# An attention kernel on eight cores: the value products of both batch elements behind each other in one slot

## The chip, the cores and the metric

The kernel runs on the 8 cores of one Trainium2 chip. Each core computes 8 of the 64 sequences by itself, with no exchange between cores. The metric is the device time in microseconds of the slowest core. The engines of a core are named as in the profile: PE (TensorE, the matrix engine; PEld is its weight loads), DVE (VectorE), ACT (ScalarE), POOL (GpSimd) and SP (SyncE, which here only starts DMAs).

## What is computed

The input is 64 sequences of 250 tokens with 128 channels. A convolution of signs with three taps, followed by a normalization, gives `h` with 248 tokens and 64 channels. To it are added an attention block and then a feed-forward block with eight experts, of which each token uses one. The change is in the attention block. For each of 8 heads with 8 channels:

```
h = tok(x)                                   # binary convolution, batch norm
q, k, v = split(layernorm(h) @ w_qkv.T + b)  # 8 heads of 8 channels
qgr, kgr = qr(q).Q, qr(k).Q
a = concat([q k^T * s, (q k^T)^2 * s, (qgr kgr^T)^2 * s])   # 24 maps
a = softmax(conv_w . batchnorm(a) + conv_b)  # 24 maps mixed to 8
h = h + (a @ v) @ w_proj.T + b_proj
h = h + experts(layernorm(h))
```

The change concerns `a @ v`: for each head, 248 x 248 probabilities times 248 x 8 values.

## The kernel before

A core takes its 8 sequences as 4 pairs of batch elements (p = 0 to 3; I call them first to last pair). The 8 heads of a pair are taken two at a time (`UH` = 2), which makes 4 units; a unit has 2 batch elements b and 2 halves t of the 248 query tokens, so 4 slots, and a pair has `NS` = 16 slots, s = 0 to 15, with `u, b, t = s // 4, s // 2 % 2, s % 2`. A running number S = 16 p + s counts them through. Every engine has its own in-order program, written out by hand as one function `slot(p, par, s, first, last)` per engine, and the engines meet only at semaphores. There is no scheduler: the order in the source is the order on the engine.

What happens in one slot S:

- PE computes the mixed scores of two heads in `scores` (line 998), first for head o = 0 and then for o = 1, each as nine matmuls in three triples: `fkh` with `Fh`, `fkl` with `Fh`, `fkh` with `Fl` (high and low parts of a split number, so that products keep float32 precision). The result lies in one of three PSUM banks; so slot S waits until the exponentials of slot S - 3 are done (`exp_done`). Between o = 0 and o = 1 stands the slot's task (`slot_task`): in slots 0 to 9 a projection for the next pair (`feature`; lines 945 and 946 for queries and keys, 957 for values, 951 for T_G1 to T_G3), and from slot 10 on (slot 5 in the last pair) `finish`, which turns and projects the output of the pair before (lines 976, 980, 984).
- DVE takes the row maxima (`row_max`, line 1786), ACT the exponentials (line 1282) into `prob`.
- PE turns the probabilities of slot S - 2 in `turn` (line 1013, four transposes into one bank), and ACT copies them to `probT` in `copy_turned` (line 1291), which counts `pt_ready`.
- Meanwhile DVE forms the mixed features of the next unit: `mixed` (line 1690, tile `fx`) from ACT's scaled part (line 1218), `high` (line 1699, the rounding cast to `Fh`), and the low part `Fl` = `fx` - `Fh`, five tiles of six on POOL (line 1495) and one on DVE (line 1706). PE waits for these at s % 4 == 0, since there a unit begins: for `hi_ready` ahead of the scores and for `lo_ready` ahead of the third triple (`Fl`). POOL also expands a small matrix for the next pair in slots 0 to 2 (`expand`, line 779, four instructions per slot; counted by `mb_ready`, for which PE waits at task T_G1 in slot 4). In slot 1 DVE also subtracts `qs` (line 1739).

The values: after 8 slots four heads (`OG` = 4, one "og") of both batch elements are turned. `values(G, S, og, b, par)` multiplies them with `vx`, the values of the tokens with a column of ones behind each head (so the softmax denominators come out with them). It issues 8 matmuls, for two halves mt of the key tokens and four heads j. Each writes 9 output rows, and the four heads are put at rows 0, 32, 64 and 96 of the array's output (`SLOT` = 32), all in one PSUM bank (`O_BANK`), b = 0 in its first 248 columns and b = 1 in the next. The profile has 16 records for these 8 float32 matmuls. When b = 1 is done, `o_ready` is counted, and ACT copies the bank out in slot 3 or 11 (`copy_out`). Before the change, b = 0 of heads 0 to 3 stands in slot 8 and b = 1 in slot 10; b = 0 of heads 4 to 7 stands in slot 0 of the next pair and b = 1 in slot 2. Each stands behind the slot's scores and ahead of its `turn`. `values` waits for `pt_ready` up to slot S - 3, and for b = 0 also for `oT_ready`, that the bank was copied out. The last og of the last pair stands in the epilogue.

Of the kernel before, what the change touches and what calls it, by code (L numbers as in the profile page):

```python
# [57 lines left out]
def audio_tower(nc, x, packs, out):  # L58
# [5 lines left out]
    with ExitStack() as ctx:  # L64
# [624 lines left out]
        def first_finish(last):  # L689

            return LAST_FINISH if last else FEATURES

        def slot_task(p, par, s, first, last, feature, finish):

            if s < FEATURES and not last:
                feature(task_base(p) + s, s, p + 1, 1 - par)
            k = s - first_finish(last)
            if not first and 0 <= k < FINISH:
                finish(task_base(p) + k + (0 if last else FEATURES), k, p - 1, 1 - par)
# [48 lines left out]
        with ExitStack() as st:  # L748
# [107 lines left out]
            with nc.Block() as block:  # L856
# [16 lines left out]
                def _(pe):  # L873
                    def turn_z2(g):

                        pe.wait_ge(z2_ready, g + 1)
                        if g == 0:

                            pe.wait_ge(side_free, task_base(NP - 1) + FINISH)
                        elif g == 1:  # L880

                            pe.wait_ge(exp_done, NS * NP - 1)
                        else:
                            pe.wait_ge(z2l_ready, g)
                        for t in range(2):
                            mm = pe.transpose(z2T(g)[:, t * NT:(t + 1) * NT],
                                              z2[:, g % 2, 2 * t:2 * t + 2, :].rearrange("p t c -> p (t c)"), ident[0:NT, 0:NT])
                        mm.then_inc(z2T_ready, 1)
# [99 lines left out]
                    def scores(p, s, par, o):  # L988

                        u, b, t = s // 4, s // 2 % 2, s % 2  # L990
                        dst = ps[0:NT, score_bank(NS * p + s), o * N:(o + 1) * N]
                        terms = [(F_, k_, ft) for F_, k_ in ((Fh, fkh), (Fh, fkl), (Fl, fkh)) for ft in range(FT)]
                        for n, (F_, k_, ft) in enumerate(terms):
                            if s % 4 == 0 and n == 2 * FT:

                                for on_pool, lo in lo_ready.items():
                                    pe.wait_ge(lo, lows(p, TILES * u + FT * (o + 1) - 1, on_pool))
                            mm = pe.matmul(dst, F_[:, u % 2, o, ft, b * N + t * NT:b * N + (t + 1) * NT],  # L998
                                           k_[:, par, ft, b * N:(b + 1) * N], start=n == 0, stop=n == len(terms) - 1)
                        return mm  # L1000

                    def turn(S, tb):

                        pe.wait_ge(exp_done, S + 1)
                        if S == NS * NP - 1:
                            pe.wait_ge(last_pt_ready, 1)
                        elif S:

                            pe.wait_ge(pt_ready, S)
                        for mt in range(2):  # L1010
                            for o in range(UH):
                                at = (UH * mt + o) * NT
                                mm = pe.transpose(ps[0:NT, T_BANK, at:at + NT],  # L1013
                                                  prob[:, tb, o, mt * NT:(mt + 1) * NT], ident[0:NT, 0:NT])
                        mm.then_inc(t_ready, 1)

                    def values(G, S, og, b, par):


                        pe.wait_ge(pt_ready, min(S + 1, NS * NP - 2))  # L1020
                        if S >= NS * NP - 2:
                            pe.wait_ge(last_pt_ready, S + 3 - NS * NP)
                        if b == 0:

                            pe.wait_ge(oT_ready, G)
                        for mt in range(2):
                            for j in range(OG):
                                mm = pe.matmul(ps[SLOT * j:SLOT * j + VW, O_BANK, b * N:(b + 1) * N],  # L1028
                                               vx[:, par, 2 * b + mt, OG * og + j, :], probT[:, b, mt, j, :],
                                               start=mt == 0, stop=mt == 1)  # L1030
                        if b == 1:
                            mm.then_inc(o_ready, 1)

                    def slot(p, par, s, first, last):
                        S = NS * p + s
                        u = s // 4
                        if s == 0:

                            pe.wait_ge(kl_ready, FT * p) if p else pe.wait_ge(rest_free, RESTS_TAKEN[R_K3])
                        if s % 4 == 0:  # L1040

                            pe.wait_ge(hi_ready, TILES * (UNITS * p + u) + FT)
                        if S >= SCORE_BANKS:

                            pe.wait_ge(exp_done, S - SCORE_BANKS + 1)
                        scores(p, s, par, 0)
                        turns_otok = not first and s == first_finish(last) + 2
                        if not turns_otok:
                            slot_task(p, par, s, first, last, feature, finish)
                        if s % 4 == 0:  # L1050
                            pe.wait_ge(hi_ready, TILES * (UNITS * p + u) + TILES)
                        if last and s == NS - 1:
                            turn_z2(0)
                        scores(p, s, par, 1).then_inc(l_ready, 1)
                        if turns_otok:
                            slot_task(p, par, s, first, last, feature, finish)
                        if s in (0, 2) and not first:
                            values(2 * p - 1, S - 3, 1, s // 2, 1 - par)
                        if s in (8, 10):
                            values(2 * p, S - 3, 0, (s - 8) // 2, par)  # L1060
                        if not (first and s < 2):
                            turn(S - 2, s % 2)

# [89 lines left out]
                    def epilogue():  # L1153
# [15 lines left out]
                        for g in range(NP):  # L1169
                            for k in range(4):  # L1170
# [5 lines left out]
                                if k == 2 and g + 2 < NP:  # L1176
                                    turn_z2(g + 2)

                    pairs(prologue, slot, epilogue)

                @block.scalar
# [927 lines left out]
```

## Time and profile before

| | |
|---|---|
| time before, three runs | 324.95 us median (323.84 to 325.69) |
| the profiled execution | 324.69 us, its slowest core (core 3) with a span of 322.9 us |
| spans of the eight cores | 320.9 to 322.9 us, mean granted clock 0.961 to 0.973 |
| PE busy | 295.3 us (91% of the span), 2496 matmul records |
| PEld, DVE, ACT, POOL busy | 258.1, 261.9, 220.4, 187.9 us |
| line 1028 (`values`) on PE | 256 records in 16 groups, 16.4 us busy, 374 ns for one |
| chain that ended last | PE 57%, DVE 19%, issue 9%, POOL 7%, ACT 5% |

The span has three parts: a prologue with loading, convolution and the first pair's features (to about 68 us), the 64 slots of the four pairs (to about 276 us), and an epilogue with the experts. All cores show the same pattern in the pairs, shifted by a microsecond or two. A row of the timeline has its start, its duration, the engine, the line and operation, the output tile and the inputs, the number of merged instructions, and in brackets for how long the engine sat idle before it and who ended that. Matmul ends are modelled and their records overlap, so the distances between starts are what one reads. A row that sums a window has the window, its length, and then busy time and number of instructions (x) for PE, PEld, DVE, ACT and POOL, the granted clock of PE, and the share and rate of the DMAs.

### The profile page before, as it was taken

How to read it: one execution, taken by the hardware profiler on the slowest of the kernel's cores; microseconds unless marked ns; L12 is line 12 of the kernel's file. 1: busy time of each engine (PE TensorE's matmuls, PEld its weight loads, DVE VectorE, ACT ScalarE, POOL GpSimd, SP SyncE). 2: the span in 40 equal slices, each digit the busy share in tenths (PEclk: the TensorE clock that was granted, in tenths of full speed). 3: DMA queues.
4: the chain of work that ended last, by engine and by line, in shares of the span. 5: the costliest groups of instructions: out<-in, count | busy, mean ns of one | idle time of the engine just before them, and what ended most of it. 6: DMA issues, size and time to landing. Idle time of an engine off the chain costs nothing.

```text
span 322.9 us, 6795 instructions; the slowest of 8 cores (320.9 to 322.9 us)
## 1 busy us (share of the span) xinstructions
PE 295.3 (91%) x2496; PEld 258.1 (80%) x2496; DVE 261.9 (81%) x604; ACT 220.4 (68%) x448; POOL 187.9 (58%) x227
## 2 busy tenths in 40 slices
PE   7779896988799999999999989999999999899990
PEld 2557563668698998898898889899799999699990
DVE  2555881499998999999999999899999882668885
ACT  3455644476878888787787878778788769838440
POOL 7552000079756588756676785647654753247895
PEclk9999567899999999999999999999999999999997
DMA  7723000000000000000000000000000000000003
GB/s 170 233 66 63 0 1 2 0 2 2 0 0 2 2 0 4 0 2 2 0 2 1 2 0 3 0 3 3 0 2 2 1 2 0 3 0 2 0 4 61
DMA packets 6517, 5.19 MB, mean 16 GB/s; under 512 B 4589, under 2 KB 5973, under 8 KB 6485
## 3 DMA queue, kind: packets, MB, share of 16 engines
q1 hardware_dynamic: 5753, 4.19, 5.1%
q10 hardware_dynamic: 732, 0.58, 0.7%
q8 instruction: 20, 0.33, 0.4%
q14 instruction: 12, 0.10, 0.1%
HBM read 3.24 MB, written 0.51 MB: 12 GB/s over the span
## 4 chain that ended last, share of the span: by engine, by line
PE 57%; DVE 19%; issue 9%; POOL 7%; ACT 5%; DMA 2%; ACTq 0%; DVEq 0%; POOLq 0%
PE ps L998 24%; PE ps L921 6%; PE ps L1013 6%; DVE fx L1690 5%; POOL Fl L1495 4%; PE ps L1028 4%; DVE Fh L1699 4%; PE ps L1075 2%; DVE nmax L1786 2%; DMA xt<-in_x 2%; PE ps L1067 1%; PE ps L918 1%; PE ps L945 1%; PE ps L976 1%; PE ps L946 1%
## 5 line engine op out<-in xcount | busy, mean ns | idle before, releaser
L1495 POOL TENSOR_TENSOR Fl<-fx,Fh 128x496 fp32r<-128x496 f32 x80 | 102.5, 1286 | 63.7 <-DVE Fh L1699 61.6
L998 PE MATMUL ps<-fkh,Fh 128*124 128x248 f32 x384 | 71.1, 294 | 1.2 <-ACT Fh L1358 0.8
L1690 DVE SCALAR_TENSOR_TENSOR fx<-fg,mix,ps 128x496 f32<-128x496 f32 x96 | 68.7, 720 | 0.7 <-ACT ps L1218 0.6
L998 PE MATMUL ps<-fkh,Fl 128*124 128x248 f32 x384 | 65.7, 279 | 3.7 <-POOL Fl L1495 3.4
L1218 ACT ACTIVATE ps<-fq,mix 128x496 f32<-128x496 f32 x96 | 65.4, 683 | 5.0 <-DVE mcl L1970 3.8
L998 PE MATMUL ps<-fkl,Fh 128*124 128x248 f32 x384 | 64.7, 277 | 0.0
L1282 ACT ACTIVATE prob<-ps,nmax 124x248 f32<-124x248 f32 x128 | 52.7, 466 | 12.0 <-DVE nmax L1786 11.8
L998 PEld LDWEIGHTS ps<-fkh,Fl 128*124 128x124 f32 x384 | 53.0, 185 | 5.2 <-POOL Fl L1495 4.8
L998 PEld LDWEIGHTS ps<-fkh,Fh 128*124 128x124 f32 x384 | 53.6, 186 | 3.8 <-ACT Fh L1358 1.2
L1291 ACT COPY probT<-ps 124x496 f32<-124x496 f32 x62 | 35.6, 573 | 29.5 <-PE ps L1013 28.9
L1699 DVE CAST Fh<-fx 128x496 fp32r<-128x496 f32 x90 | 55.6, 618 | 0.0
L998 PEld LDWEIGHTS ps<-fkl,Fh 128*124 128x124 f32 x384 | 52.9, 185 | 0.0
L1786 DVE TENSOR_REDUCE nmax<-ps 124x2 f32<-124x496 f32 x64 | 42.7, 667 | 10.5 <-PE ps L998 10.3
L1013 PE MATMUL ps<-masks,prob 124*124 124x124 f32 x256 | 38.5, 272 | 0.8 <-ACT probT L1291 0.8
L1013 PEld LDWEIGHTS ps<-masks,prob 124*124 124x124 f32 x256 | 28.2, 138 | 7.2 <-issue 6.4
L1028 PE MATMUL ps<-probT,vx 124*9 124x248 f32 x256 | 16.4, 374 | 0.4 <-DVE probT L1668 0.4
L1478 POOL TENSOR_TENSOR fg<-fg 124x256 f32<-124x256 f32 (+2 forms) x16 | 15.3, 956 | 0.6
L921 PE MATMUL ps<-wlh,Fl 128*124 128x264 f32 (+1 forms) x64 | 13.0, 284 | 0.0
L921 PE MATMUL ps<-wll,Fh 128*124 128x264 f32 (+1 forms) x64 | 12.9, 282 | 0.0
L921 PE MATMUL ps<-wlh,Fh 128*124 128x264 f32 (+1 forms) x64 | 12.9, 282 | 0.0
L1568 POOL TENSOR_TENSOR vx<-oT,late 124x256 f32<-124x256 f32 x1 | 0.7, 737 | 20.3 <-DVE mbl L779 20.3
L1633 DVE SCALAR_TENSOR_TENSOR fg<-late,pick,ps 124x512 f32<-124x512 f32 x16 | 12.0, 748 | 0.6
(266 smaller groups left out, 526.1 us busy)
## 6 DMA issues: line engine op xcount, KB each, us to landing
xt<-in_x SPq DMA_DIRECT2D x3, 224.0 KB, 6.1
late<-in_late SPq DMA_DIRECT2D x1, 644.0 KB, 10.3
oT<-in_wall SPq DMA_DIRECT2D x1, 520.0 KB, 10.8
zs<-zh SPq DMA_DIRECT2D x8, 62.0 KB, 2.1
zs<-zl SPq DMA_DIRECT2D x8, 62.0 KB, 2.1
out_dram<-h_all SPq DMA_DIRECT2D x4, 112.0 KB
wf<-in_wf SPq DMA_DIRECT2D x1, 416.0 KB, 8.8
weights<-in_weights SPq DMA_DIRECT2D x1, 256.0 KB, 7.4
```

The lines of the kernel that those rows point to most:

```text
L921: mm = pe.matmul(dst, hp[:, g % 2, c, at:at + NT], w_[:, c, lo:hi], start=False, stop=hp is hidh and w_ is wlh and c == 1)
L998: mm = pe.matmul(dst, F_[:, u % 2, o, ft, b * N + t * NT:b * N + (t + 1) * NT], k_[:, par, ft, b * N:(b + 1) * N], start=n == 0, stop=n == ...
L1013: mm = pe.transpose(ps[0:NT, T_BANK, at:at + NT], prob[:, tb, o, mt * NT:(mt + 1) * NT], ident[0:NT, 0:NT])
L1028: mm = pe.matmul(ps[SLOT * j:SLOT * j + VW, O_BANK, b * N:(b + 1) * N], vx[:, par, 2 * b + mt, OG * og + j, :], probT[:, b, mt, j, :], sta ...
L1218: nc.scalar.activation(part(n), fq[:, (par + shift) % 2, ft, :], ACT.Copy, scale=mix[:, 0, ft, head:head + 1]).then_inc(part_ready, 1)
L1282: ins = nc.scalar.activation(prob[:, sp_, o, :], ps[0:NT, score_bank(S), o * N:(o + 1) * N], ACT.Exp, bias=nmax[:, sp_, o:o + 1])
L1291: nc.scalar.copy(probT[:, b, :, j:j + UH, t * NT:(t + 1) * NT], ps[0:NT, T_BANK, 0:2 * UH * NT].rearrange("p (m o n) -> p m o n", m=2, o=U ...
L1478: gp.tensor_tensor(chosen[:, k, 0:m, 0:n], chosen[:, k, 0:m, 0:n], chosen[:, k, 0:m, n:2 * n], ALU.add).then_inc(halved, 1)
L1495: gp.tensor_tensor(Fl[:, u % 2, o, ft, :], fx[:, k % 4], Fh[:, u % 2, o, ft, :].bitcast(F32), ALU.subtract).then_inc(lo_ready[True], 1)
L1690: nv.scalar_tensor_tensor(out=fx[:, k % 4], in0=fg[:, (par + shift) % 2, ft, :], scalar=mix[:, 1, ft, head:head + 1], in1=part(n), op0=ALU ...
L1699: nv.tensor_copy(Fh[:, u % 2, o, ft, :], fx[:, k % 4]).then_inc(hi_ready, 1)
L1786: nv.tensor_reduce(nmax[:, sp_], ps[0:NT, score_bank(S), 0:PW].rearrange("p (o n) -> p o n", o=UH), AX.X, ALU.max, negate=True).then_inc(n ...
```

## The change

In `slot` of PE, the b = 0 group of `values` is taken out of slots 0 and 8 and put ahead of the b = 1 group in slots 2 and 10. That is seven groups: slot 8 of four pairs and slot 0 of three. `values` itself, the tiles, all other engines and the epilogue stay as they are. Since `values` is now called with an S two larger, the b = 0 group waits for a `pt_ready` that is two larger: the same count as the b = 1 group.

```diff
@@ slot(p, par, s, first, last) of PE @@
-                        if s in (0, 2) and not first:
-                            values(2 * p - 1, S - 3, 1, s // 2, 1 - par)
-                        if s in (8, 10):
-                            values(2 * p, S - 3, 0, (s - 8) // 2, par)
+                        if s == 2 and not first:
+                            for b in range(2):
+                                values(2 * p - 1, S - 3, 1, b, 1 - par)
+                        if s == 10:
+                            for b in range(2):
+                                values(2 * p, S - 3, 0, b, par)
                         if not (first and s < 2):
                             turn(S - 2, s % 2)
```

On PE, the end of slot 0 of the second pair and the beginning of slot 1 stand before the change as follows (998 scores, 1028 values, 1013 turn, 945 and 946 the task):

```order
L998 MATMUL ps<-fkh,Fl 124x248 x3
L1028 MATMUL ps<-probT,vx 9x248 x8
L1013 MATMUL ps<-masks,prob 124x124 x4
L998 MATMUL ps<-fkh,Fh 124x248 x3
L998 MATMUL ps<-fkl,Fh 124x248 x3
L998 MATMUL ps<-fkh,Fl 124x248 x3
L945 MATMUL ps<-zs,whi 128x496
```

After it, at the same place of PE:

```order
L998 MATMUL ps<-fkh,Fl 124x248 x3
L1013 MATMUL ps<-masks,prob 124x124 x4
L998 MATMUL ps<-fkh,Fh 124x248 x3
L998 MATMUL ps<-fkl,Fh 124x248 x3
L998 MATMUL ps<-fkh,Fl 124x248 x3
L945 MATMUL ps<-zs,whi 128x496
```

The turn follows the scores of slot 0 directly. The end of slot 2 of the same pair, on PE, before:

```order
L946 MATMUL ps<-zs,wlo 128x496
L998 MATMUL ps<-fkh,Fh 124x248 x3
L998 MATMUL ps<-fkl,Fh 124x248 x3
L998 MATMUL ps<-fkh,Fl 124x248 x3
L1028 MATMUL ps<-probT,vx 9x248 x8
L1013 MATMUL ps<-masks,prob 124x124 x4
```

And after:

```order
L946 MATMUL ps<-zs,wlo 128x496
L998 MATMUL ps<-fkh,Fh 124x248 x3
L998 MATMUL ps<-fkl,Fh 124x248 x3
L998 MATMUL ps<-fkh,Fl 124x248 x3
L1028 MATMUL ps<-probT,vx 9x248 x16
L1013 MATMUL ps<-masks,prob 124x124 x4
```

The 8 matmuls of b = 0 now stand directly ahead of the 8 of b = 1, and `turn` of slot 2 stands behind both.

## Rows read from the trace of the kernel before

**Rows 1.** Busy time by window, core 3; columns as told above.
```profile
68.00:123.00 55.00, 50.69 (x424) 46.39 (x424) 52.35 (x84) 42.95 (x85) 40.40 (x41) 1.00 0.00 1
123.00:176.00 53.00, 52.36 (x472) 48.23 (x471) 50.05 (x88) 43.03 (x89) 37.14 (x40) 1.00 0.01 2
...
230.00:276.00 46.00, 45.07 (x423) 41.74 (x421) 36.78 (x68) 35.38 (x75) 24.30 (x26) 1.00 0.00 1
```

**Rows 2.** PE's waits from 98 to 276 us: total, times, longest.
```profile
PE ps L998 <- POOL Fl L1495: 2.0, 5, 0.5
```

**Rows 3.** Timeline of PE: three of the places where it waited for POOL.
```profile
124.33 0.60 PE L998 MATMUL ps<-fkh,Fl 128*124 128x248 f32 x3 [0.39 <-POOL Fl L1495]
...
139.26 0.61 PE L998 MATMUL ps<-fkh,Fl 128*124 128x248 f32 x3 [0.24 <-POOL Fl L1495]
...
192.90 0.61 PE L998 MATMUL ps<-fkh,Fl 128*124 128x248 f32 x3 [0.54 <-POOL Fl L1495]
```

**Rows 4.** Timeline of DVE: where it waited for PE around the moved groups.
```profile
105.31 0.68 DVE L1786 TENSOR_REDUCE nmax<-ps 124x2 f32<-124x496 f32 x1 [0.31 <-PE ps L998]
...
111.38 0.67 DVE L1786 TENSOR_REDUCE nmax<-ps 124x2 f32<-124x496 f32 x1 [0.20 <-PE ps L998]
...
128.00 0.73 DVE L1735 SCALAR_TENSOR_TENSOR fq<-ps,late,qa 128x496 f32<-128x496 f32 x1 [0.20 <-PE ps L946]
...
161.62 0.26 DVE L1755 RECIPROCAL rden<-ps 124x16 f32<-124x16 f32 x1 [0.38 <-PE ps L976]
...
193.55 0.68 DVE L1786 TENSOR_REDUCE nmax<-ps 124x2 f32<-124x496 f32 x1 [0.43 <-PE ps L998]
```

**Rows 5.** DVE's waits from 98 to 276 us: total, times, longest.
```profile
DVE rden L1755 <- PE ps L976: 0.8, 2, 0.4
```

**Rows 6.** Timeline of PE: ends of slots 8 and 9, first pair.
```profile
100.72 0.50 PE L998 MATMUL ps<-fkh,Fl 128*124 128x248 f32 x3
101.15 1.02 PE L1028 MATMUL ps<-probT,vx 124*9 124x248 f32 x16
102.11 0.64 PE L1013 MATMUL ps<-masks,prob 124*124 124x124 f32 x4
102.51 0.58 PE L998 MATMUL ps<-fkh,Fh 128*124 128x248 f32 x3
...
104.76 0.52 PE L998 MATMUL ps<-fkh,Fl 128*124 128x248 f32 x3
105.11 0.59 PE L1013 MATMUL ps<-masks,prob 124*124 124x124 f32 x4
105.46 0.58 PE L998 MATMUL ps<-fkh,Fh 128*124 128x248 f32 x3
```

**Rows 7.** PE in windows of 0.04 us: last score matmul, first and last wave.
```profile
100.94 0.28 PE L998 MATMUL ps<-fkh,Fl 128*124 128x248 f32 x1
101.15 0.40 PE L1028 MATMUL ps<-probT,vx 124*9 124x248 f32 x4
...
101.78 0.39 PE L1028 MATMUL ps<-probT,vx 124*9 124x248 f32 x4
```

**Rows 8.** Last pair: ACT's copy in slot 1, PE's values in slot 2.
```profile
235.17 0.57 ACT L1291 COPY probT<-ps 124x496 f32<-124x496 f32 x1
...
237.14 1.02 PE L1028 MATMUL ps<-probT,vx 124*9 124x248 f32 x16
```

**Rows 9.** DVE's subtraction for qs, POOL's first expansion, second and third pair.
```profile
127.48 0.57 POOL L779 TENSOR_TENSOR mbh<-mch,masks 128x128 fp32r<-128x128 f32 x1
128.76 1.29 DVE L1739 TENSOR_TENSOR qs<-qa,qs 64x496 fp32r<-64x496 f32 x1
...
181.32 0.58 POOL L779 TENSOR_TENSOR mbh<-mch,masks 128x128 fp32r<-128x128 f32 x1
182.32 1.58 DVE L1739 TENSOR_TENSOR qs<-qa,qs 64x496 fp32r<-64x496 f32 x1
```

**Rows 10.** DVE's cast of Fh: duration ns min/median/max, first and last start.
```profile
L1699 DVE CAST Fh<-fx x90: 403/478/1462, 73.4 to 264.5; 128x496 fp32r<-128x496 f32 x90
```

## The prediction

> **What bounds the kernel now.** I read the busy times by stage first, then PE's order of work, then who ends the waits. A pair of batch elements is 16 slots; the four pairs fill about 68 to 276 us of the span. In the second pair PE is busy 52.36 of 53.00 us and in the last 45.07 of 46.00, at a granted clock of 1.00, while DVE has 50.05 and 36.78 [rows 1]. So PE sets the pace, but in the first three pairs DVE is almost as full, and a microsecond taken from PE counts only where DVE (and POOL behind it) doesn't set the next meeting point. The waits show where that is. PE waits for POOL's low halves at L1495 in 5 places, 2.0 us in all [rows 2]: at slot 0 of each pair (124.33) and at slot 4 (139.26 and 192.90) [rows 3]. DVE waits for PE in slot 9 (105.31, 0.31 us), slot 11 (111.38, 0.20; 161.62, 0.38), once in slot 1 (128.00, 0.20), and after the third pair's slots 0 to 3 only at 193.55 [rows 4]. Between 161.62 and 193.55 it waits for PE nowhere: that stretch runs at DVE's pace, and whatever PE gains inside it, it loses again at 192.90.
>
> **What is moved.** Seven groups of `values` (batch element b = 0, 8 matmuls, 16 records each) leave slot 8 of four pairs and slot 0 of three, and stand in slot 10 and slot 2 ahead of the b = 1 group. Nothing is added or left out; no DMA, ScalarE, VectorE or GpSimd instruction moves, and the two groups of the epilogue stay apart.
>
> What does one group cost PE? In slot 9, which has none, PE goes from the start of the last score triple (104.76) over `turn` (105.11) to the next scores (105.46) in 0.70 us. In slot 8, with a group, the same way is 100.72, 101.15, 102.11, 102.51: 1.79 us [rows 6]. The group costs 1.79 - 0.70 = **1.09 us**. Its inside is smaller. The 16 records start in four waves of four; the first wave starts at 101.15 and the last at 101.78, so a wave takes 0.63 / 3 = 0.21 us [rows 6, 7]. Four waves are 0.84 us. The remaining 0.25 us is paid once per entry and exit: 0.21 instead of 0.12 us from the last score matmul to the first wave, 0.33 instead of 0.21 us from the last wave to `turn` (102.11 - 101.78), and 0.40 instead of 0.35 us for `turn` itself. Two groups behind each other should cost 1.09 + 0.84 instead of 2 x 1.09: **0.25 us saved in each of seven places**.
>
> The Trainium skill says that changing the tiling mode of the array (not merely the tile) drains TensorE (TensorEngine Tiling (Array Packing), Key Properties). The 0.33 against 0.21 us after the last wave [rows 6, 7] agrees with it; a group alone does not tell a drain on the mode from one on the exchange of b, and by that page the exchange of b would be free and the saving the 0.25 us above.
>
> No row shows the seam between b = 0 and b = 1. Bounds: if it streams, 0.25 us is saved; if it costs what an entry and exit cost, 0. Below nothing it can't fall, since a seam dearer than leaving and entering the mode has no reason here. I take 0.25: the seam also holds a wait, but one already met, and `turn`, which carries two met waits, follows the last score matmul at its ordinary step (three matmuls in 104.76 to 105.11, then `turn`) [rows 6].
>
> **Does the moved group wait for more?** Its `pt_ready` count is now that of slot S - 3 with S two larger: the copy that ScalarE makes in slot 1. In the last pair that copy ends at 235.17 + 0.57 = 235.74, and the group starts at 237.14, or 1.09 earlier (236.05) once slot 0 is lighter [rows 8]. It is met with 0.3 us to spare. `oT_ready` was met two slots before. The b = 0 result is read only by the copy-out in slots 3 and 11, which waits for b = 1 anyway. `turn` of slots 0 and 8 comes 1.09 us sooner, that of slots 2 and 10 0.25 us sooner: nothing on PE but the b = 0 group comes later, and it has no reader that comes before b = 1.
>
> **Where the saving arrives.** (a) Slot 10 of pairs 1, 2 and 3: DVE waits for PE in slot 11 (0.20, 0.38 and, since the two such waits sum to 0.8, the like in the third pair) [rows 4, 5], so DVE, POOL and ScalarE all move by 0.25, and the meeting at slot 0 of the next pair moves with them: 3 x 0.25 = 0.75. (b) Slot 2 of the second and third pair: PE reaches slot 4 0.25 us earlier, but POOL's tile there decides (139.26, 192.90) [rows 3]. Covered by POOL: 0. (c) Slots 2 and 10 of the last pair: PE waits nowhere behind them until the epilogue: 2 x 0.25 = 0.50. Sum **1.25 us**.
>
> Besides, DVE gets work sooner in slots 1 and 9. Slot 9's 0.31 us is given back in slot 11, where PE is again later. Slot 1's 0.20 us could bring POOL forward and so shorten the wait at 139.26, which would return up to 0.20 us. I count 0. Right behind stands VectorE's subtraction for qs (L1739). It started 1.28 and 1.00 us after POOL's first expansion (L779 at 127.48 and 181.32) and took 1.29 and 1.58 us, ending 2.57 and 2.58 us after it both times [rows 9]: its end hangs on POOL, not on its own start. The Trainium skill says that VectorE and GpSimd hold their shared port pair as an exclusive lock, and whoever starts first has it for one instruction (SBUF — State Buffer, on the shared port pair). By that rule an earlier start would get the port an operation earlier, and the sum would be 1.45 us; the two rows speak for 1.25.
>
> The profiled execution took 324.69 us with a span of 322.9, and the median of the three runs is 324.95, 0.26 above. 324.69 - 1.25 = 323.44 on the profile's scale; on that of the median 324.95 - 1.25 = **323.7 us**, a gain of 0.38%.
>
> **Rivals.**
> 1. *All seven count.* If POOL comes forward in slots 1 to 4 (the 0.20 us above, in the second pair, and something like it in the third), up to 7 x 0.25 + 0.20 = 1.95 us: 323.0 us. For it: DVE's wait at 128.00. Against it: DVE waits for nothing in those slots of the third pair, and the row pair of L1739.
> 2. *The change doesn't do what it says.* The seam drains as an exit and entry do, or the stretches up to slot 0 are DVE's own so far that its start in slot 11 doesn't carry: 324.7 to 325.0 us. For it: no row shows the seam, and DVE has 50.05 of 53 us [rows 1]. Against: DVE's idle in slot 11 is ended by PE [rows 4, 5].
> 3. *Slower: casts that run into POOL.* DVE's cast of Fh (L1699) takes 0.40 us at best and 1.46 at worst, 0.48 in the middle of 90 [rows 10], and lies between POOL's tiles. DVE now arrives up to 0.31 us earlier in slots 9 and 1 but not in the others, so its phase against POOL changes. A cast pushed from the best to the worst costs 1.06 us where DVE sets the pace. From the second such cast on (1.25 / 1.06) the gain is gone; four of them, one per pair, make 4.24 - 1.25 = +3.0: 327.9 us. Against it: POOL's tile starts only after DVE's cast, so the two find the same phase again within a slot, and every pair shows almost the same times.
>
> **How the numbers follow.** Forecast (1.25 us) 0.60; rival 1 0.15; rival 2 0.17; rival 3 0.08. 0.5% is about what a measurement of this kernel can tell from no change: 1.62 us, that is below 323.33 or above 326.57 us. The forecast lies 0.4 us on the near side of that, and medians of three runs, themselves between 323.84 and 325.69, may fall across it in three of ten such cases: 0.18; with most of rival 1 (0.13) faster is 0.31. Slower is rival 3, 0.08. The rest is 0.61. The range reaches from rival 1 with some scatter, 322.6, over rival 2 to 325.2; rival 3 and the scatter are left out. Signs are the same for the forecast and rival 1, so no second range is needed.
>
> **What would show it.** In the profile of the changed kernel: 32 records in eight waves 0.21 us apart, first wave to `turn` about 1.80 us instead of 2 x 0.96; from slot 8's scores straight to `turn`; slot-9 and slot-1 waits of DVE gone and those of slot 11 grown slightly; PE's waits at slot 0 as they were, and those at slot 4 longer by up to 0.25 us. A gap over 0.21 us between fourth and fifth wave would refute the step on the seam; slot-4 waits that don't grow would speak for rival 1; casts of L1699 whose mean over 90 rises would speak for rival 3.

## The result, and the profile after

| | before | changed | |
|---|---|---|---|
| median, 22 runs each on the same chips | 324.84 us | 323.05 us | 1.79 us less |
| range of the runs | 323.70 to 327.41 | 321.88 to 326.01 | |
| ratio | | 0.9952 | 95% interval 0.9931 to 0.9973 |
| profiled execution, span of its slowest core | 324.69 us, 322.9 | 322.87 us, 321.0 | |
| first to last row maximum, that core | 199.82 us | 198.02 us | 1.80 us less |

The change is 0.48% faster, just inside the 0.5% that I called no change, with an interval that excludes zero. The forecast of 323.7 us was 0.65 us too high; the range of 322.6 to 325.2 holds the result. In gains, 1.25 us were forecast and 1.79 measured. The measured time lies at rival 1's 323.0 us, not at the forecast.

The span of a core varies by some 2 us from core to core with its start: the first row maximum of the 64 slots starts 73 to 77 us after the first instruction. What the change touches lies between the first and the last row maximum. DVE's timeline gives it, here before and after:

```profile
75.87 0.66 DVE L1786 TENSOR_REDUCE nmax<-ps 124x2 f32<-124x496 f32 x1
...
275.69 0.68 DVE L1786 TENSOR_REDUCE nmax<-ps 124x2 f32<-124x496 f32 x1
```

```profile
76.00 0.66 DVE L1788 TENSOR_REDUCE nmax<-ps 124x2 f32<-124x496 f32 x1
...
274.02 0.68 DVE L1788 TENSOR_REDUCE nmax<-ps 124x2 f32<-124x496 f32 x1
```

275.69 - 75.87 = 199.82 us, and 274.02 - 76.00 = 198.02 us. I call this the **pair time**. Over the eight cores of a profile it agrees within 0.2 us before and 0.3 us changed, and within 0.4 us in every profile below whose cores keep the same clock, so it resolves tenths where whole runs scatter by a microsecond. Below, pair times are means of cores 0, 3 and 5 where nothing else is said: 199.87 before, 198.12 changed, 1.75 us less. On all eight cores it is 199.88, 198.07 and 1.81 us less.

The doubled group, in PE's timeline of the changed kernel (core 0, end of slot 10 of the first pair), is what [rows 6] showed for single groups:

```profile
106.25 0.50 PE L998 MATMUL ps<-fkh,Fl 128*124 128x248 f32 x3
106.68 1.86 PE L1028 MATMUL ps<-probT,vx 124*9 124x248 f32 x32
108.47 0.64 PE L1013 MATMUL ps<-masks,prob 124*124 124x124 f32 x4
108.87 0.58 PE L998 MATMUL ps<-fkh,Fh 128*124 128x248 f32 x3
```

From the first wave to `turn` it takes 108.47 - 106.68 = 1.79 us; the forecast was 1.80, and two single groups take 2 x 0.96. Windows of 0.04 us show the waves, as [rows 7] did:

```profile
106.68 0.40 PE L1028 MATMUL ps<-probT,vx 124*9 124x248 f32 x4
...
107.31 0.60 PE L1028 MATMUL ps<-probT,vx 124*9 124x248 f32 x8
...
107.52 0.60 PE L1028 MATMUL ps<-probT,vx 124*9 124x248 f32 x8
...
108.15 0.39 PE L1028 MATMUL ps<-probT,vx 124*9 124x248 f32 x4
```

The fourth wave starts at 107.31, the fifth at 107.52: the seam costs the ordinary 0.21 us. The whole way from 106.25 to 108.87 is 2.62 us, less 0.70 for the score triple and `turn` it is 1.92, against 2 x 1.09 = 2.18. One junction saves **0.26 us**.

Where did 7 x 0.26 = 1.82 us arrive? The start of a slot's row maximum, counted from the first one, tells it:

| row maximum of | before (core 3) | changed (core 0) | gained so far |
|---|---|---|---|
| first pair, slot 11 | 35.51 | 35.21 | 0.30 |
| second pair, slot 4 | 64.04 | 63.56 | 0.48 |
| second pair, slot 11 | 86.91 | 86.05 | 0.86 |
| third pair, slot 4 | 117.68 | 116.81 | 0.87 |
| third pair, slot 11 | 140.57 | 139.31 | 1.26 |
| last pair, slot 4 | 168.16 | 166.69 | 1.47 |
| last pair, slot 11 | 189.04 | 187.26 | 1.78 |
| last pair, slot 15 | 199.82 | 198.02 | 1.80 |

So the third pair's slot 2 gave nothing, as forecast. The second pair's slot 2 gave about 0.20 us where I had counted 0, and slot 10 of the second and third pair 0.38 and 0.39 where I had counted 0.25. That the total comes to seven times 0.26 is chance: one of the seven gave nothing, and two gave more than a junction saves.

PE's waits of the changed kernel at the places of [rows 3], and one that is new (PE's timeline, core 0):

```profile
138.91 0.61 PE L998 MATMUL ps<-fkh,Fl 128*124 128x248 f32 x3 [0.36 <-POOL Fl L1497]
...
178.77 0.49 PE L945 MATMUL ps<-zs,whi 128*128 128x496 f32 x1 [0.57 <-ACT qa L1239]
...
192.16 0.60 PE L998 MATMUL ps<-fkh,Fl 128*124 128x248 f32 x3 [0.55 <-POOL Fl L1497]
```

In slot 1 of the third pair PE now comes to the next pair's projection before ACT has emptied its bank, and waits 0.57 us. That is part of the 1.09 us taken out of slot 0, and costs nothing, since PE has to wait for DVE and POOL in slots 3 and 4 anyway.

DVE's waits of [rows 4] at the same places, now:

```profile
104.87 0.66 DVE L1788 TENSOR_REDUCE nmax<-ps 124x2 f32<-124x496 f32 x1
...
111.21 0.68 DVE L1788 TENSOR_REDUCE nmax<-ps 124x2 f32<-124x496 f32 x1 [0.50 <-PE ps L998]
...
161.01 0.26 DVE L1757 RECIPROCAL rden<-ps 124x16 f32<-124x16 f32 x1 [0.72 <-PE ps L976]
...
192.81 0.68 DVE L1788 TENSOR_REDUCE nmax<-ps 124x2 f32<-124x496 f32 x1 [0.42 <-PE ps L998]
```

The wait in slot 9 (0.31) is gone, and those in slot 11 have grown from 0.20 to 0.50 and from 0.38 to 0.72. DVE runs ahead for two slots and then waits for PE again.

### The profile page after: what moved, and what is told of

Its sections match the earlier page's. It is cut to its first block, busy times and chain, and to the rows that moved or that the text cites. A ratio compares the mean times of both kernels' runs of the same rounds, so it can differ in the third digit from the quotient of the medians.

```text
span 321.0 us, 6795 instructions; the slowest of 8 cores (319.2 to 321.0 us)
## 1 busy us (share of the span) xinstructions
PE 293.5 (91%) x2496; PEld 258.6 (81%) x2496; DVE 260.6 (81%) x604; ACT 220.8 (69%) x448; POOL 187.8 (58%) x227
## 4 chain that ended last, share of the span: by engine, by line
PE 56%; DVE 19%; issue 9%; POOL 7%; ACT 5%; DMA 2%; ACTq 0%; DVEq 0%; POOLq 0%
PE ps L998 24%; PE ps L921 6%; PE ps L1013 6%; DVE fx L1692 5%; DVE Fh L1701 4%; POOL Fl L1497 4%; PE ps L1028 3%; PE ps L1077 3%; DVE nmax L1788 2%; DMA xt<-in_x 2%; PE ps L1069 1%; PE ps L918 1%; PE ps L976 1%; PE ps L945 1%; PE ps L951 1%
## 5 line engine op out<-in xcount | busy, mean ns | idle before, releaser
L1028 PE MATMUL ps<-probT,vx 124*9 124x248 f32 x256 | 15.1, 373 | 0.4 <-DVE probT L1670 0.4
```

## Experiments

The theory (A): a junction of two groups saves an entry and an exit, and the places that PE paces pass it on. The rival (B): what counts is that slots 0 and 8 became lighter, so that DVE and ACT get their work earlier; that the groups touch is incidental.

**One half of the change: slot 8 to slot 10 only.**

```diff
                         if s in (0, 2) and not first:
                             values(2 * p - 1, S - 3, 1, s // 2, 1 - par)
-                        if s in (8, 10):
-                            values(2 * p, S - 3, 0, (s - 8) // 2, par)
+                        if s == 10:
+                            for b in range(2):
+                                values(2 * p, S - 3, 0, b, par)
```

> Only the four moves from slot 8 to slot 10 are made; b = 0 stays in slot 0. Theory A (each pair of groups put together saves one entry and exit, 0.27 us, and slot 11 passes it on, with 0.12 us more in the second and third pair where a cast of DVE no longer falls on POOL's work): 4 x 0.27 + 2 x 0.12 = 1.3 us below the kernel before, ratio 0.9960; first wave to turn in slot 10 1.79 us. Rival B (the gain comes from the lighter slots 0 and 8, which let DVE and ACT run ahead, not from adjacency): about four sevenths of the whole 1.8 us, 1.0 us, and it should appear also where the two groups don't touch (run e3_apart).

Measured: ratio 0.9951 (0.9931 to 0.9970), 322.64 against 324.59 us. The interval takes in the expected 0.9960 and doesn't separate it from the whole change. The pair time does: 198.50 us, 1.37 us less than before. On core 3 slot 11's row maximum has gained 0.29, 0.69 and 1.11 us in the first three pairs: 0.40 and 0.42 us for the second and third pair's junctions, much as in the changed kernel.

**The other half: slot 0 to slot 2 only.**

```diff
-                        if s in (0, 2) and not first:
-                            values(2 * p - 1, S - 3, 1, s // 2, 1 - par)
+                        if s == 2 and not first:
+                            for b in range(2):
+                                values(2 * p - 1, S - 3, 1, b, 1 - par)
                         if s in (8, 10):
                             values(2 * p, S - 3, 0, (s - 8) // 2, par)
```

> Only the three moves from slot 0 to slot 2 are made; b = 0 stays in slot 8. Theory A: in the last pair 0.27 us, in the second 0.20 us (POOL's tile before slot 4 meets DVE's cast no more), in the third nothing, since PE waits for POOL in slot 4: 0.47 us, ratio 0.9985, together with e1_only_slot10 the whole 1.8 us. Theory of the record (only the last pair counts): 0.25 us. Rival B: three sevenths of 1.8, 0.8 us.

Measured: ratio 0.9986 (0.9963 to 1.0009), 324.22 us. The pair time is 199.40 us, 0.47 us less than before. The two halves sum to 1.84 us, the whole was 1.75: they add within the scatter of the pair times.

**Moved, but not touching.** Both groups stand in slots 2 and 10, with `turn` between them.

```diff
-                        if s in (0, 2) and not first:
-                            values(2 * p - 1, S - 3, 1, s // 2, 1 - par)
-                        if s in (8, 10):
-                            values(2 * p, S - 3, 0, (s - 8) // 2, par)
+                        if s == 2 and not first:
+                            values(2 * p - 1, S - 3, 1, 0, 1 - par)
+                        if s == 10:
+                            values(2 * p, S - 3, 0, 0, par)
                         if not (first and s < 2):
                             turn(S - 2, s % 2)
+                        if s == 2 and not first:
+                            values(2 * p - 1, S - 3, 1, 1, 1 - par)
+                        if s == 10:
+                            values(2 * p, S - 3, 0, 1, par)
```

> Both groups stand in slots 2 and 10 as in the changed kernel, but turn stands between them, so each pays its own entry and exit. Theory A: PE needs the same time as before, 1.09 us per group; 0 to 0.2 us below the kernel before, ratio 0.999 to 1.000. Rival B (moving, not adjacency): about 1.8 us below it, ratio 0.9945.

Measured: ratio 0.9991 (0.9973 to 1.0009), 324.51 us; pair time 199.77 us, 0.10 less than before. That decides between A and B. PE's timeline (core 0, slot 10 of the first pair):

```profile
104.86 0.51 PE L998 MATMUL ps<-fkh,Fl 128*124 128x248 f32 x3
105.29 1.02 PE L1028 MATMUL ps<-probT,vx 124*9 124x248 f32 x16
106.25 0.64 PE L1013 MATMUL ps<-masks,prob 124*124 124x124 f32 x4
106.82 1.02 PE L1028 MATMUL ps<-probT,vx 124*9 124x248 f32 x16
107.77 0.61 PE L998 MATMUL ps<-fkh,Fh 128*124 128x248 f32 x3
```

From 104.86 to 107.77 it takes 2.91 us, less 0.70: 2.21 for two groups, 1.10 each. The groups are two slots nearer than before and as dear as before.

**The opposite dose.** On the kernel before, the b = 0 group is cut into its two halves mt, in slots 0 and 1, or 8 and 9. `values` takes the halves that it is to issue as a further argument (its own lines are left out here).

```diff
-                        if s in (0, 2) and not first:
-                            values(2 * p - 1, S - 3, 1, s // 2, 1 - par)
-                        if s in (8, 10):
-                            values(2 * p, S - 3, 0, (s - 8) // 2, par)
+                        if s in (0, 1) and not first:
+                            values(2 * p - 1, NS * p - 3, 1, 0, 1 - par, (s,))
+                        if s in (8, 9):
+                            values(2 * p, NS * p + 5, 0, 0, par, (s - 8,))
+                        if s == 2 and not first:
+                            values(2 * p - 1, S - 3, 1, 1, 1 - par)
+                        if s == 10:
+                            values(2 * p, S - 3, 0, 1, par)
```

> The opposite dose on the kernel before: the b = 0 group is cut into its two halves mt, the first in slot 0 or 8, the second in slot 1 or 9, so that seven entries and exits are added where the change takes seven away. Theory A: 0.25 to 0.27 us each; those of slots 8 and 9 (four) and of the last pair's slot 0 count, those before slot 4 of the second and third pair are covered by POOL: 5 x 0.26 = 1.3 us slower than before, ratio 1.004, at most 7 x 0.27 = 1.9 us. Rival B: the work only moves half a microsecond later; no difference.

Measured: ratio 1.0020 (1.0008 to 1.0031), 325.27 us; pair time 200.71 us, 0.84 more than before. The sign is A's, the size is two thirds of the 1.3 us that I expected. PE's timeline of one half group (core 0, slot 8 of the first pair):

```profile
99.33 0.50 PE L998 MATMUL ps<-fkh,Fl 128*124 128x248 f32 x3
99.77 0.61 PE L1028 MATMUL ps<-probT,vx 124*9 124x248 f32 x8
100.30 0.64 PE L1013 MATMUL ps<-masks,prob 124*124 124x124 f32 x4
100.71 0.58 PE L998 MATMUL ps<-fkh,Fh 128*124 128x248 f32 x3
```

A half costs 100.71 - 99.33 - 0.70 = 0.68 us, two halves 1.36 against 1.09 for a whole group: PE pays 0.27 us for each cut, as expected. On core 0 slot 11's row maximum stands 0.29 us later than before (core 3) in the first pair, 0.19 in the second, 0.38 in the third, and 0.86 in the last. The first and the last pair passed on three cuts at 0.27; the second and third pair, four cuts, passed on 0.1 us in all. Those in slots 8 and 9 there passed on 0.13 and 0.16 us (means of eight cores): the cast of DVE ahead of slot 11's row maximum took 0.41 us in both pairs where it had taken 0.73 and 0.74. The third pair's cut in slots 0 and 1 passed on nothing, and of the second pair's 0.26 us, 0.2 us were regained by slot 8: PE's wait for POOL in slot 4 is gone there. So a shift in either direction can end in a shorter cast or wait.

**What POOL holds back in slot 4.** PE's waits at 139.26 and 192.90 [rows 3] end with a low tile that stands in POOL's queue behind slot 2's expansions. On the changed kernel the third expansion (four instructions) is done in slot 1. The constant that POOL writes in slot 2 (a memset for task T_Q3) then also has to wait for POOL's last low tile.

```diff
-                        if s < 3 and not last:
-                            expand(p + 1, s)
+                        if s < 2 and not last:
+                            for third in ((0,), (1, 2))[s]:
+                                expand(p + 1, third)
@@ feature of POOL, k == T_Q3 @@
                                 pool.wait_ge(mb_ready, q)
+                                pool.wait_ge(lo_ready[True], lows(q - 1, tile_stepped(T_Q3) - 1, True))
```

> The changed kernel, with POOL's third expansion (four instructions of L779, 1.7 us) done in slot 1 behind the second instead of in slot 2, so that the low tile for which PE waits in slot 4 is no longer behind it. If POOL's queue sets slot 4: PE's waits there (0.35 and 0.54 us in the first pair, 0.36 in the second, 0.55 in the third) shrink or go, up to 1.8 us below the changed kernel, 321.3 us. Rival: DVE sets the pace there (it waits nowhere in slots 0 to 3), and the low tile can't come before DVE's cast; the expansions in slot 1 push POOL's next low tiles back by some 0.3 us: no gain, or 0.3 us per pair slower.

Measured: ratio 0.9936 (0.9895 to 0.9978), 322.60 us with 324.73 before. The pair time of cores 0, 3 and 5 was 196.14 us, 2.0 less than the changed kernel's; yet the run gained little on it. So I ran it again beside the changed kernel, and once alone on the kernel before.

> The changed kernel once more, as the yardstick of this call: 1.8 us below the kernel before, ratio 0.9945 to 0.9955; first to last row maximum in the pairs 198.0 to 198.2 us.

Measured: ratio 0.9964 (0.9933 to 0.9995), 323.83 us with 325.19 before; pair time 198.09 us.

> The changed kernel with the early expansions once more (the kernel of e4_expand_early), now beside e6_changed_again on the same chip. By its first profile the pairs took 196.1 us from the first to the last row maximum, 2.0 less than the changed kernel, so 2.0 us below e6_changed_again and 3.7 below the kernel before, ratio about 0.9885. Rival: the epilogue or the loading at the start gives the gain back, ratio 0.993 as in its first, few runs.

Measured: ratio 0.9913 (0.9877 to 0.9948), 322.73 us: 1.1 us below the changed kernel, not 2.0.

> The kernel before with the early expansions alone, the value products left in slots 0, 2, 8 and 10. If the two gains add: 2.0 us below the kernel before, pairs 197.8 us, ratio 0.994. If POOL's wait in slot 4 was what swallowed the change's saving in slot 2 of the third pair, they more than add: this run gains 1.6 to 1.75 us, and the 0.27 us of the third pair's slot 2 appears only in e7_expand_again.

Measured: ratio 0.9982 (0.9946 to 1.0019), 324.89 us. Both yardsticks show how far whole runs scatter: ratios of 0.9945 to 0.9955 and, further below, 0.9945 to 0.9965 were expected of the changed kernel, and 0.9964 and 0.9924 came out, while its pair times were as expected. In these two runs the times didn't follow the gains that I expected, because the cores of one execution fell apart. Here are their pair times, parted by PE's clock behind slot 3 of the first pair:

| | cores that kept the clock | cores that lost it |
|---|---|---|
| expansions alone, on the kernel before | six: 198.02 to 198.15 | two: 201.08, 201.11 |
| with the change, second time | four: 196.16 to 196.22 | three: 199.28 to 199.31; one 197.79 |
| with the change, first time | six: 196.08 to 196.25 | two: 199.34, 199.36 |

The cores that kept the clock tell whether the gains add. The expansions alone take them from 199.88 to 198.07 us (1.81 less), the change on top to 196.19 (another 1.88, where it gave 1.81 by itself). The second pair's slot 2 now gives its 0.27 us. The third pair's, of which I expected the same, still gives nothing (0.92 us between the two kernels before it and 0.93 behind it), though PE's waits for POOL in slot 4 are gone from both pairs.

The time of a run is that of its slowest core. Of the second time with the change, core 0 lost and core 5 kept: PE's busy time, number of instructions and granted clock in stretches of 4 us, first core 0 and then core 5:

```profile
78.00:82.00 4.00, 1.79 (x16) 1.00 0.00 0
82.00:86.00 4.00, 3.94 (x19) 0.52 0.00 0
86.00:90.00 4.00, 4.00 (x25) 0.63 0.00 0
90.00:94.00 4.00, 4.00 (x38) 1.00 0.00 0
```

```profile
79.40:83.40 4.00, 3.05 (x25) 1.00 0.01 4
83.40:87.40 4.00, 3.95 (x35) 1.00 0.00 0
```

PE's timeline of the same core 0 shows what stood before the fall, and the same place in the kernel before follows it:

```profile
79.29 0.51 PE L998 MATMUL ps<-fkh,Fl 128*124 128x248 f32 x3
82.06 0.36 PE L957 MATMUL ps<-whi,zs 128*124 128x64 f32 x1 [2.26 <-DVE fq L1739]
...
84.43 0.82 PE L998 MATMUL ps<-fkl,Fh 128*124 128x248 f32 x3
85.05 0.82 PE L998 MATMUL ps<-fkh,Fl 128*124 128x248 f32 x3
```

```profile
82.92 0.30 PE L957 MATMUL ps<-whi,zs 128*124 128x64 f32 x1 [1.46 <-DVE fq L1735]
```

In slot 3 of the first pair PE waited 2.26 us for DVE's product instead of 1.46, then stood at about half clock: the triples follow each other in 0.62 us (84.43 to 85.05) where [rows 6] shows 0.35. A granted clock near 0.5 is the lower of two levels, 1.2 of 2.4 GHz. It lasted from 82 to about 89 us, and cost this core 3.1 us. The wait grew by 0.80 us because of three DVE instructions beside POOL's expansions. The subtraction for qs, which [rows 9] show bound to them, took 1.96 us instead of 1.59 with four more of them in slot 1. The low tile and the cast behind it took 0.90 and 0.61 us instead of 0.67 and 0.41. The first of the three (DVE's timeline, core 0):

```profile
76.58 1.96 DVE L1743 TENSOR_TENSOR qs<-qa,qs 64x496 fp32r<-64x496 f32 x1
```

It ends within the seventh expansion of POOL's row of twelve, the one that takes 0.83 us where its neighbours take 0.40:

```profile
77.97 0.83 POOL L779 TENSOR_TENSOR mbh<-mch,masks 128x128 fp32r<-128x128 f32 x1
```

The Trainium skill says that a TensorE which sits idle too long has its clock throttled, and that it takes steady work to bring it back (TensorE: Matmul & The Clock Gate, Part 1). A fall behind a wait agrees with that in kind, but here the same wait had it on some cores and not on others. In this execution all four cores with that wait (0, 3, 6 and 7) fell in the first pair, core 3 a little later and for less. The other four had their half clock already in slots 0 and 1 (core 5: 0.50 from 75 to 77 us), which cost them little, and came through slot 3 with waits of 0.98 to 1.01 us at full clock. With the expansions alone, core 0 waited 2.27 us in the same place and kept its clock, and core 3 waited 2.26 us and lost it.

Nor is the fall new. In the kernel before, cores 4, 5 and 6 lost the clock behind the ordinary wait. Core 4, PE's wait and then two stretches behind it:

```profile
81.06 0.29 PE L957 MATMUL ps<-whi,zs 128*124 128x64 f32 x1 [1.45 <-DVE fq L1735]
```

```profile
82.00:84.00 2.00, 2.00 (x12) 0.51 0.00 0
84.00:86.00 2.00, 2.00 (x14) 0.64 0.00 0
```

From 86 us on the clock is 1.00 again, and the three cores have pair times of 199.94 to 199.97 us against 199.78 to 199.91 for the others: it cost 0.1 us. So the early expansions didn't bring the fall, they made it longer and dear: on the seven cores that lost 3.0 to 3.2 us the low level lasted until 88 to 90 us.

What parts the cores is when PE goes on behind that wait, counted from the core's own first instruction. In the twelve profiles, the cores with a wait of 1.43 to 1.46 us at line 957 fell if PE went on at 81.44 us or before, and kept the clock if it went on at 81.63 or later. With a wait of 2.25 to 2.27 us the two bounds are 82.91 and 82.98. No run here varies that moment by itself or shows why it matters.

**The same, without the first pair.** If the first pair's slot 3 is what spoils it, the expansions may stay there as they were.

```diff
-                        if s < 2 and not last:
-                            for third in ((0,), (1, 2))[s]:
+                        if s < 3 and not last:
+                            for third in ((s,) if first else ((0,), (1, 2), ())[s]):
                                 expand(p + 1, third)
```

> The changed kernel with the early expansions in the second and third pair's slots alone; in the first pair they stay in slots 0 to 2. In e7_expand_again and e4_expand_early two to three of the eight cores lost 3.1 us in slots 3 to 8 of the first pair, where PE ran at half clock (0.52 and 0.63 granted) after a wait for DVE in slot 3, and the slowest core sets the time. If that is what ate the gain: no core drops its clock there, the pairs take 196.8 us on all cores (1.3 less than the changed kernel, 0.6 to 0.65 for each of the two pairs), and the run is 3.0 us below the kernel before, ratio 0.991. Rival: the drop comes with any shift of the pairs, and shows at another place; ratio 0.995.

Measured: **321.76 us with 325.04 before, ratio 0.9907 (0.9875 to 0.9939)**. The pair times of the eight cores are 196.78 to 196.98 us, where 196.8 was expected, and no core's span stands out (318.2 to 319.6). That no core would drop its clock there didn't hold: core 1 waited 1.46 us and stood at 0.50 from 82 to 84 us, as cores of the kernel before do, and has the 196.98.

> The changed kernel as yardstick on the same chip: pairs 198.0 to 198.2 us on every core, ratio 0.9945 to 0.9965 against the kernel before.

Measured beside it: 323.19 us, ratio 0.9924 (0.9888 to 0.9959), pair times 197.97 to 198.21 us. So the version with earlier expansions in two pairs beats the changed kernel by 1.4 us in runs and 1.2 us in pair time (196.87 against 198.07, eight cores), and the kernel before by 3.3 us. The intervals of the two ratios overlap; it is the pair times that part them.

## Why the prediction was right, and where it was off

- **Cost of a group, and of a junction.** 1.09 us and 0.25 us were worked out from starts alone. The changed kernel shows 0.26, the two groups that don't touch 1.10 each, and a further cut costs 0.27. The seam that no row showed streams at 0.21 us. This step held.
- **The moved group waits for nothing.** Held for the group. But "nothing on PE comes later" looked only at what follows the groups. Taking 1.09 us out of slot 0 also brought PE to a task whose bank ACT had not emptied (0.57 us in the third pair). It was hidden by the waits for DVE and POOL that follow in slots 3 and 4.
- **The third pair's slot 2 is covered by POOL.** The number held: 0.87 us gained before it, 0.87 behind it. The reason held only in part. PE's wait for the low tile in slot 4 did not grow by 0.25 us (0.54 before, 0.55 now), since PE had lost 0.57 us to ACT in slot 1. What shrank was a wait for POOL's expansion at the task ahead of it, which the prediction leaves out (first line below, kernel before). And with the expansions moved, slot 4 has no wait for POOL, yet slot 2 gives nothing: PE waits in slot 3 for DVE's product, 0.78 us with the expansions alone (core 0) and 0.23 us with the change on top (core 5, second line). So DVE's own pace, which the prediction named for this stretch, covers slot 2 even without POOL.

```profile
190.95 0.38 PE L951 MATMUL ps<-qs,mbh 128*128 128x248 f32 x1 [0.34 <-POOL mbl L779]
```

```profile
185.44 0.29 PE L957 MATMUL ps<-whi,zs 128*124 128x64 f32 x1 [0.23 <-DVE fq L1739]
```

- **The second pair's slot 2 gives 0.** This step failed, by 0.20 us. I had named the possible 0.20 us and ruled it out with qs. The qs part was right: DVE's row maximum in slot 1 came at 129.94, with 0.27 us gained as one slot before. The gain came two slots later. In slot 3 DVE no longer waited 0.44 us for PE. That wait stood in the trace before, at 136.45, and the prediction's list of DVE's waits passes over it. Without it DVE was early, and its cast ran earlier against POOL's tile. The tile for which PE waits starts at 137.70 before and at 137.55 now, and lets PE go at 139.26 and 138.91: 1.56 us and 1.36 us. Before, the cast had started 0.02 us ahead of it; in the two rows of the changed kernel it starts 0.34 us ahead. First DVE before, then DVE after, then POOL after:

```profile
136.45 0.68 DVE L1786 TENSOR_REDUCE nmax<-ps 124x2 f32<-124x496 f32 x1 [0.44 <-PE ps L998]
137.04 0.72 DVE L1690 SCALAR_TENSOR_TENSOR fx<-fg,mix,ps 128x496 f32<-128x496 f32 x1
137.68 0.41 DVE L1699 CAST Fh<-fx 128x496 fp32r<-128x496 f32 x1
```

```profile
135.98 0.67 DVE L1788 TENSOR_REDUCE nmax<-ps 124x2 f32<-124x496 f32 x1
136.57 0.72 DVE L1692 SCALAR_TENSOR_TENSOR fx<-fg,mix,ps 128x496 f32<-128x496 f32 x1
137.21 0.53 DVE L1701 CAST Fh<-fx 128x496 fp32r<-128x496 f32 x1
```

```profile
137.55 3.94 POOL L1497 TENSOR_TENSOR Fl<-fx,Fh 128x496 fp32r<-128x496 f32 x3
```

  That the start of the cast lengthens POOL's tile is read from these two kernels and from two more (with slot 2 only, the cast starts 0.34 us ahead and PE goes 0.17 us sooner than before; with the groups apart, 0.03 ahead and as before). It wasn't tried by itself.
- **Slot 10 gives 0.25 each.** In the first and the last pair 0.27 to 0.31. In the second and third 0.38 and 0.39, which is the term I sized too small. Beyond the gain already there in slot 8, PE's `finish` in slot 11 came 0.26 us sooner, and behind it a cast of DVE took 0.41 us instead of 0.73. Before and after:

```profile
162.12 0.73 DVE L1716 CAST fkh<-kx 128x496 fp32r<-128x496 f32 x1
162.78 0.66 DVE L1786 TENSOR_REDUCE nmax<-ps 124x2 f32<-124x496 f32 x1
```

```profile
161.51 0.41 DVE L1718 CAST fkh<-kx 128x496 fp32r<-128x496 f32 x1
162.05 0.68 DVE L1788 TENSOR_REDUCE nmax<-ps 124x2 f32<-124x496 f32 x1
```

- **The sum.** 5 x 0.26 = 1.30 us are the junctions that PE's pace passes on, 0.20 the tile of slot 4, 2 x 0.12 the shorter casts: 1.74 us, where the pair time shows 1.75 on the mean of three cores and 1.81 on that of all eight. The terms were read off after the result, so this adds up what was seen and tests nothing. The 0.44 us that I missed are all of one kind: DVE and POOL meeting at another moment.
- **The rivals.** Rival 1 (1.95 us, 323.0 us) came nearer in size than the forecast, and one part of it was real: the second pair's 0.20 us, by another way than it said. Its mechanism as a whole was not: the third pair's slot 2 counted for nothing. Rival 2 fell with the seam. Rival 3, casts that run into POOL, had the right place and the wrong sign: the shifts were to the good, and the cast's mean went from 618 to 614 ns over 90. Its kin showed up only when POOL's work was moved, and there the price was the clock's rather than the cast's.

## What to carry to other kernels

A group of matmuls in another array shape can cost an entry and an exit besides its own streaming (0.26 us here, read from starts; that it is the shape, and nothing else about the group, was not tried by itself), and putting two such groups behind each other saves one entry and one exit. Multiply that only by the places that the engine paces, and expect tenths more or less from every point where DVE and POOL share work. A core-by-core measure between two marks in the trace settles differences of tenths of a microsecond that whole runs leave open; and when a gain in most cores doesn't reach the time, look at the slowest core's granted clock.

## What the runs showed of the hardware that I had not expected

- Behind one wait of PE in the first pair, some cores of one execution went on near half clock and others at 1.00. With a wait of 1.45 us the fall cost 0.1 us of pair time (kernel before), and with 2.26 us it cost 3.0 to 3.2 us on seven of eight cores. The cores that fell are those whose PE went on earliest after the core's first instruction (81.44 us or before against 81.63 or later, for the short wait).
- DVE's subtraction for qs took 1.29 to 1.60 us beside POOL's row of eight short expansions, and mostly 1.96 us beside a row of twelve. Starting 0.99 us behind the first of them it took 1.59 and 1.96 us, and starting 1.28 us behind the first of eight it took 1.29. It ended within the sixth of eight or the seventh of twelve, which itself took 0.83 to 0.85 us instead of 0.40.
